# A fused macaron block (expert layer, attention, expert layer): routing ahead of the shared experts, gates applied inside the experts, folded value weights, per-step semaphores, and three shared blocks moved forward

**Profiler page.** The page is one execution under the profiler, slowest core; times in us unless marked ns, Lnnn a source line. Parts: engine busy times, 40 slices in busy tenths (PEclk is TensorE's granted clock), DMA queues, the critical chain, the costliest instruction groups (busy, mean ns, idle before and its releaser), DMA issues. The chain is left out here.

```text
span 1100.2 us, 19732 instructions
## 1 busy us (share of the span) xinstructions
PE 911.3 (83%) x5226; PEld 695.1 (63%) x5226; DVE 712.3 (65%) x2690; ACT 634.1 (58%) x1836; POOL 590.9 (54%) x625
## 2 busy tenths in 40 slices
PE   3777775399999996589999999960699999996997
PEld 2666664287878885245555555540488887874886
DVE  3897875355556553467999999874255555553676
ACT  3765652165556654488888888840355555553332
POOL 1577777365656654200566666577366665554222
PEclk9898887599999998699999999975699999998999
DMA  7411111223233322201212210011133223222454
GB/s 215 130 52 51 51 54 49 61 83 86 83 83 85 88 83 73 76 28 31 65 52 73 67 55 32 30 44 60 52 88 85 82 85 84 78 83 75 115 167 140
DMA packets 114509, 84.59 MB, mean 77 GB/s; under 512 B 15202, under 2 KB 105444, under 8 KB 114404
## 3 DMA queue, kind: packets, MB, share of 16 engines
q1 hardware_dynamic: 95808, 47.89, 16.3%
q0 software_dynamic: 16896, 34.77, 9.4%
q10 hardware_dynamic: 1700, 0.66, 0.2%
HBM read 42.74 MB, written 40.51 MB: 76 GB/s over the span
## 5 line engine op out<-in xcount | busy, mean ns | idle before, releaser
L796 POOL DMA_INDIRECT results<-arena x272 | 263.0, 967 | 196.4 <-DVE arena L781 194.6
L599 POOL DMA_INDIRECT pairs<-PAY,POS x256 | 255.0, 996 | 131.2 <-issue 78.6
L775 DVE TENSOR_TENSOR H<-bank,SG 128x256 f32<-128x256 f32 x272 | 115.6, 425 | 120.2 <-ACT SG L822 119.5
L874 PEld LDWEIGHTS bank<-WOE,HT 128*128 128x128 f32 x1088 | 147.2, 191 | 49.7 <-issue 44.7
L874 PE MATMUL bank<-WOE,HT 128*128 x1088 | 171.7, 281 | 2.3 <-ACT HT L826 2.3
L822 ACT ACTIVATE SG<-bank 128x256 f32<-128x256 f32 x272 | 104.3, 384 | 93.4 <-PE bank L864 92.8
L826 ACT ACTIVATE HT<-bank 128x256 f32<-128x256 f32 x272 | 104.5, 384 | 83.4 <-PE bank L880 83.3
L786 DVE TENSOR_TENSOR XSL<-bank,XSH 128x128 fp32r<-128x128 f32 x272 | 79.3, 292 | 103.0 <-ACT XSH L830 103.0
L862 PE MATMUL bank<-WEH,XSL 128*128 x272 | 132.7, 488 | 2.9 <-DVE XSL L786 0.2
L885 PE MATMUL bank<-ident,arena 128*128 128x128 f32 x272 | 77.4, 285 | 63.8 <-DMA arena<-pairs 63.4
L830 ACT ACTIVATE XSH<-bank 128x128 fp32r<-128x128 f32 x272 | 74.2, 273 | 70.4 <-PE bank L885 70.2
(11 more groups left out here) (154 smaller groups left out, 1791.2 us busy)
## 6 DMA issues: line engine op xcount, KB each, us to landing
arena<-pairs SPq DMA_DIRECT2D x272, 64.5 KB, 1.9
Y<-results SPq DMA_DIRECT2D x64, 256.0 KB, 3.2
results<-arena POOLq DMA_INDIRECT x272
X<-L_attn_batch SPq DMA_DIRECT2D x16, 256.0 KB, 3.1
pairs<-PAY,POS POOLq DMA_INDIRECT x256, 2.4
out<-X SPq DMA_DIRECT2D x16, 256.0 KB, 3.4
pairs<-pad_rows SPq DMA_DIRECT2D x16, 64.5 KB, 2.9
big<-L_ffn_w_in_eDF SPq DMA_DIRECT2D x1, 1024.0 KB, 5.8
```

What stands on the lines that cost most here:

```text
L599: pool.indirect_dma_start(pairs, bass.IndirectOffsetOnAxis(ap=POS[:, b.buf, j, c:c + 1], axis=0), PAY[:, b.buf, c, j, :], None).then_inc(s ...
L775: st.signals(dve.tensor_tensor(H[:, t.buf % 2, :], bank[2 + t.buf % 2][:, F:2 * F], SG[:, t.buf % 2, :], ALU.mult), k["e_hid"], done + t.i ...
L796: pool.indirect_dma_start(results, bass.IndirectOffsetOnAxis(ap=XS[:, t.buf, D:D + 1].bitcast(U32), axis=0), YO[:, t.buf, :], None).then_i ...
L874: mm = pe.matmul(bank[6 + od.buf % 2][:, 0:D], HT[:, od.buf % 2, c * P:(c + 1) * P], WOE[:, ds(e * FC * D + c * D, D)], start=(c == 0), st ...
```

**Timings so far.**

| what | value |
|---|---|
| time, median of 3 runs | 1098.37 us (1098.05 to 1101.85) |
| the profiled execution | 1101.96 us, span 1100.2 us, granted clock 0.922 |
| busy | PE 911.3, PEld 695.1, DVE 712.3, ACT 634.1, POOL 590.9 us |
| stage 1 | about 0 to 207 us |
| stage 2 (experts) | about 207 to 435 us |
| stage 3 (attention) | about 447 to 778 us |
| stage 4 (experts) | about 780 to 1005 us |
| stage 5 (shared, results, store) | about 1008 to 1098 us |

**Computes.**

```python
def ffn(x):                       # x: 8192 x 128
    scores = x @ router           # 8192 x 8
    gates = sigmoid(top-2 scores, others -inf)       # 8 x 8192
    xe = x[None] * gates[:, :, None]
    h = silu(xe @ w_in_e) * (xe @ w_swiglu_e)        # per expert
    out = sum over experts of h @ w_out_e
    return out + (silu(x @ w_in_sh.T) * (x @ w_sw_sh.T)) @ w_out_sh.T

def attn(x):                      # per sequence, keys in 4 tiles of 128
    q, k, v = x @ Wq.T + bq, x @ Wk.T + bk, x @ Wv.T + bv
    w = softmax within each key tile of q @ k.T / sqrt(128)
    o = sum over tiles of w @ v, divided by (sum of w + 1e-6)
    return o @ Wo.T + bo

x = x + 0.5 * ffn(layernorm(x))
x = x + attn(layernorm(x))
x = x + 0.5 * ffn(layernorm(x))
```

**Patch.**

- Stage 1 begins without waiting for the weights: block 0 of X and the router are loaded first. Block i is routed ahead of its shared expert (in one PE step: transposes and scores of block i+2, ranks of block i+1, up products of block i-1), with four buffers in place of two. Setup of the weights is inside the stage.
- Rows are scattered without the gate; a row has 130 columns in place of 129, the last one being the gate. The expert applies it: as the scale of the Silu and as the scalar of the product `H`.
- Attention: `Wv` is multiplied once by `Wo`, so no projection follows; the product of probabilities and values gives token rows directly, 16 products of 128 columns in place of 4 of 512. The biases take one matmul with two partitions instead of two matmuls. Each of the four steps of a block has its own semaphore. Layernorm's root is an exponential of a logarithm, so that no table is loaded inside. The layernorm before attention moves from DVE to ACT, the adding of expert results from DVE to POOL, up to 12 blocks ahead. Routing runs three blocks behind in place of four.
- After the attention's table, the shared expert of the second layer is done for 3 blocks (`EARLY`), and stage 5 does 13.

The diff, cut to its core:

```diff
@@ scatter: no gate in the payload @@
-            st.signals(dve.tensor_scalar(GATE[:, b.buf, :, :], TNH[:, b.buf, :, :], 0.5, 0.5, ALU.mult, ALU.add), k["gate_done"], n + 1)
...
-                ins = dve.tensor_scalar(PAY[:, b.buf, 0, j, 0:D], XN[:, b.buf, j, :],
-                                               GATE[:, b.buf, j, 0:1], None, ALU.mult)
+                    dve.tensor_scalar(PAY[:, b % RB, :, :, AT_GATE:AT_GATE + 1],
+                                      TNH[:, b % 2, :, :].rearrange("p j c -> p c j").unsqueeze(3),
+                                      0.5, 0.5, ALU.mult, ALU.add).then_inc(k["gated"], 1)
@@ stage 1, PE @@
+                for i in range(-2, NB + 2):
+                    if 0 <= i + 1 < NB:
...
+                        pe_rank(pe, i + 1)
+                    if 0 <= i + 2 < NB:
+                        turn(i + 2)
+                    if 0 <= i - 1 < NB:
+                        up(i - 1, 0)
+                    if 0 <= i + 2 < NB:
...
+                        pe_score(pe, i + 2, XT1[:, (i + 2) % RB, :])
+                    if 0 <= i - 1 < NB:
+                        up(i - 1, 1)
+                    if 0 <= i - 2 < NB:
+                        down(i - 2)
+                    if i == -1:
+                        turn_weights()
+                    if i == 0:
+                        fold_weights()
@@ experts @@
-                            st.signals(dve.tensor_tensor(H[:, t.buf % 2, :], bank[2 + t.buf % 2][:, F:2 * F],
-                                                     SG[:, t.buf % 2, :], ALU.mult), k["e_hid"], done + t.i + 1)
+                            dve.scalar_tensor_tensor(out=H[:, i % 2, :], in0=bank[2 + i % 2][:, F:2 * F], scalar=gate(i),
+                                                     in1=SG[:, i % 2, :], op0=ALU.mult, op1=ALU.mult)\
+                               .then_inc(k["e_hid"], 1)
...
-                            act.activation(SG[:, t.buf % 2, :], bank[2 + t.buf % 2][:, 0:F], ACT.Silu)\
+                            act.activation(SG[:, i % 2, :], bank[2 + i % 2][:, 0:F], ACT.Silu, scale=gate(i))\
@@ attention, PE @@
-                    pe.matmul(bank[2][:, :], V[:, c.buf, g, :], PT[:, g % 2, :], start=(g == 0),
-                              stop=(g == G - 1)).then_inc(k["av_made"], 1)
...
-                        pe_bias(bank[3], 1)
-                        for j in range(BT):
-                            mm = pe.matmul(chunk(bank[3], j), OT[:, j * P:(j + 1) * P], WT4[:, 3, :],
-                                           start=False, stop=(j == BT - 1))
-                        mm.then_inc(k["proj_made"], 1)
+                def attend(b, a):
+
+                    pe.wait_ge(k["v_ready"], b + 1)
+                    pe.wait_ge(p_copied[a], b + 1)
+                    for g in range(G):
+                        mm = pe.matmul(chunk(bank[2], a), PT[:, a % 2, g * P:(g + 1) * P], V[:, b % 2, g, :],
+                                       start=False, stop=(a == BT - 1 and g == G - 1))
+                    mm.then_inc(av_made[a], 1)
@@ attention, DVE @@
+                for i in range(-3, NB + 3):
...
+                dve_table(dve, st, 1)
+                for i in range(-2, EARLY):
+                    dve_shared_step(dve, i, 0, EARLY, KH, KL, SSG, HID)
@@ attention, POOL @@
+                for i in range(-13, NB):
+                    if 0 <= i + 12 < NB:
+                        added(i + 12)
+                    if 0 <= i < NB:
+                        second(i)
+                    if 0 <= i + 13 < NB:
+                        total(i + 13)
+                    if 0 <= i < NB:
+                        scatter(i)
@@ attention, ACT @@
-            act.activation(SD[:, which, :], MV[:, which, :, 1], ACT.Sqrt, bias=eps_c[:, :]).then_inc(k[name], 1)
+                    act.activation(LA[:, :], MA[:, b % 4, :, 1], ACT.Ln, bias=eps_c[:, :]).then_inc(k["a_log"], 1)
...
+                    act.activation(RA[:, b % 4, :], LA[:, :], ACT.Exp, scale=-0.5).then_inc(k["a_rstd"], 1)
...
+                act_shared(act, 0, EARLY, KH, SSG)
@@ stage 5 @@
+                pe_shared(pe, EARLY, NB, KH, KL, HID)
```

More of the change, by code:

```diff
@@ L35, in __init__ @@
     def __init__(self, eng, sem, n=0):
-        self.eng, self.sem, self.base, self.n, self.last = eng, sem, 0, n, None
+        self.eng, self.sem, self.n = eng, sem, n
     def did(self, ins):
@@ L40, in did @@
         self.n += 1
-        self.last = None
         return ins
-    def signals(self, ins, sem, count):
-        ins.then_inc(sem, 1)
-        self.last = sem, count
     def mark(self):
-        return self.last or (self.sem, self.base + self.n)
+        return self.sem, self.n
     def settle(self):
[L53 to L73, removed]
+        self.eng.wait_ge(self.sem, self.n)
 def macaron(nc, batch, wq, bq, wk, bk, wv, bv, wo, bo, router, w_in_sh, w_out_sh, w_sw_sh,
@@ L174, in macaron @@
         PICK = sb("PICK", [P, BT, TOPK, E])
[L175 to L216, removed]
+        POS = sb("POS", [P, RB, BT, TOPK], U32)
         vec = sem("vector_steps")
@@ L234, in macaron @@
         stored = sems("stored", 2)
-        def x_block(b):
[L237 to L244, removed]
+        s_made = sems("s_made", BT)
+        m_ready = sems("m_ready", BT)
+        probs_ready = sems("probs_ready", BT)
@@ new lines, in pe_turn, with pe_score @@
+        def pe_turn(pe, n, pay, to):
+            pe.wait_ge(k["normed"], n + 1)
+            for j in range(BT):
+                mm = pe.transpose(chunk(to, j), pay[:, 0, j, 0:D], ident[:, :])
+            mm.then_inc(k["xt_turned"], 1)
+        def pe_score(pe, n, xt):
+            pe.wait_ge(k["xt_copied"], n + 1)
+            if n:
+                pe.wait_ge(k["topped"], n)
+            for j in range(BT):
+                mm = pe.matmul(bank[1][:, j * E:(j + 1) * E], chunk(xt, j), RT[:, :], start=True, stop=True)
+            mm.then_inc(k["scored"], 1)
@@ L483, in act_payload @@
-        def act_payload(act, b, done):
-            n = done + b.i
-            act.wait_ge(k["gate_done"], n + 1)
-            if due(BT * TOPK * 16 * (done // 2 + b.uses)):
-                act.wait_ge(scattered[b.buf], BT * TOPK * 16 * (done // 2 + b.uses))
-            for j in range(BT):
-                ins = act.activation(PAY[:, b.buf, 1, j, 0:D], XN[:, b.buf, j, :], ACT.Copy,
-                                     scale=GATE[:, b.buf, j, 1:2])
-            ins.then_inc(k["pay1"], 1)
-        def dve_moments(dve, st, b, which, sem_, count):
-            dve.wait_ge(sem_, count)
-            for j in range(BT):
-                st.did(dve.bn_stats(ST[:, which, j, :], tile_of(X, BT * b.i + j).rearrange("p a d -> p (a d)")))
-            return st.mark()
@@ L632, in pe_shared_down @@
-        def pe_shared_down(pe, b, done):
-            n = done + b.i
-            pe.wait_ge(k["hid1"], n + 1)
-            if (done or isinstance(n, int)) and due(n):
-                pe.wait_ge(k["shared_added"], n)
-            for j in range(BT):
-                for c in range(FC):
-                    mm = pe.matmul(chunk(bank[6], j), SHH_T[:, b.buf, c * W + j * P:c * W + (j + 1) * P], WOS[:, c, :],
-                                   start=(c == 0), stop=(c == FC - 1))
-            mm.then_inc(k["down"], 1)
@@ L738, in _, with up @@
-                unrolled(NB, 1, 1, body)
-            @block.gpsimd
-            def _(pool):
-                unrolled(NB, 0, 0, lambda at: pool_scatter(pool, at(0), 0))
-                for s in scattered:
-                    pool.wait_ge(s, BT * TOPK * 16 * NB // 2)
-        def experts(done):
-            first = done == 0
-            ffn = 0 if first else 1
-            with nc.Block() as block:
+                def up(b, c):
+                    if b == 0 and c == 0:
+                        pe.wait_ge(k["prep_done"], 3)
+                    pe.wait_ge(k["xt_split"], b + 1)
+                    if b:
+                        pe.wait_ge(k[f"hid{c}"], b)
+                    for g in range(2):
+                        ps = bank[2 + 2 * c + g]
+                        w = slice(g * F + c * P, g * F + (c + 1) * P)
+                        pe.matmul(ps[:, :], SHL[:, w], XTH[:, b % RB, :], start=True, stop=False)
+                        pe.matmul(ps[:, :], SHH[:, w], XTL[:, b % RB, :], start=False, stop=False)
+                        mm = pe.matmul(ps[:, :], SHH[:, w], XTH[:, b % RB, :], start=False, stop=True)
+                    mm.then_inc(k[f"up{c}"], 1)
@@ new lines, in down @@
+                def down(b):
+                    pe.wait_ge(k["hid0"], b + 1)
+                    pe.wait_ge(k["hid1"], b + 1)
+                    if b:
+                        pe.wait_ge(k["shared_added"], b)
+                    for j in range(BT):
+                        for c in range(FC):
+                            mm = pe.matmul(chunk(bank[6], j), HID[:, b % 2, c * W + j * P:c * W + (j + 1) * P], WOS[:, c, :],
+                                           start=(c == 0), stop=(c == FC - 1))
```

(127 more changed lines are left out.)

1461 lines of the change are left out of this document (759 added, 702 removed).

**Predicted.** The prediction took stage 1 as bound by POOL's scatters, attention by PE and its tail by POOL. Gains of 17 + 16 + 11 + 15 less 8 made 51 us, so 1047 us, range 1025 to 1075.

**After the run.** Run time went up by 1.5%.

The changed kernel took 1114.07 us (median of 10 runs, 1110.23 to 1121.03), the kernel before 1098.86 us (10 runs, 1092.11 to 1101.85). The ratio is 1.0149, with a 95% interval of 1.0121 to 1.0178: the change made the kernel 1.5% slower, where 1047 us had been forecast.

What follows compares the result with a forecast made beforehand.

Steps and rivals of the forecast that it cites:

- The step that failed: Stage 1: POOL's scatters bind it at 1.27 us each; the first starts at 17 to 20 us, saving about 17 us.
- 1.0 us less of PE a block: Attention, bound by PE: projection, biases and value product together save 1.0 us per block, times 16 makes 16 us.
- 11 us from the tail: Attention's tail, where only POOL works: one block less of lag saves its scatters and gate product, about 11 us.
- The mis-sized term: Attention on PE: the value product as 32 passes of 128 columns takes 4.6 us, against 3.9 us for eight wide passes.
- The early shared blocks: Last stage and attention's tail: three shared blocks moved save 15 us, of which 8 us are returned.
- The experts: The expert stages: they should stay as they are.
- The rival path: Attention blocks take 3 us more each and early shared blocks gain nothing: 1118 us; slower by over 0.5% had chance 0.04.

**Why the prediction was wrong.**

**The step that failed** was that stage 1 is bound by POOL's scatters and that an earlier first scatter would be an earlier end, 17 us of gain. Stage 1 lost 62 us instead. The first scatter did come 17.2 us sooner (18.9 us in place of 36.1), but I took the pace after it as given. In the kernel before the positions were ready when POOL came to them (0.9 us of wait from 40 to 180 us). The change rewrote the order of the lists that make them, and I gave that order no term. From 60 to 240 us of the changed kernel POOL waits 61.4 us for positions. The stage was then no longer bound by the scatters.

**The main cause of the slower time** is the order of DVE's and PE's instruction lists in stage 1. Each block is routed there (its experts picked, its rows given places) ahead of its shared expert. DVE adds the down product of block i-2 before it picks block i+2, and PE's down product stands behind the up products, which stand behind the transpose that DVE's layernorm releases. So PE and DVE take turns: one step is the sum of both, 14.6 us on average against POOL's 10.2 us for a block, and the scatters run over 228.5 us in place of 166.3. That it is the order is shown by moving on DVE one product and the add to one step later, with the same instructions in all: a block takes 11.8 us, the last scatter starts 42 us sooner (205.3 in place of 247.4 us), and the kernel takes 1072.57 us in place of 1114.07, a ratio of 0.9772 to the kernel before. With the add alone moved it is 1101.62 us. Some 20 of the 62 us by which the scatters' run had grown stay.

The PSUM page of the Trainium skill (PSUM — Partial Sum Buffer, "Engine vs sequencer instructions") states that the queues of ScalarE, VectorE and GpSimd are strict FIFO and that matmuls start and complete in program order. The trace agrees: in the changed kernel the scores of one block are done on PE at 188.6 us, but DVE, with 2.0 us of idle time meanwhile, takes them up at 193.7, behind the product, the add and a piece of the weights.

**A slow PE clock** has a part in the length of a step, and no run separates it. The granted clock was 0.73 from 60 to 180 us against 0.87 before, and the up products there took 0.53 to 0.62 us each against 0.39 to 0.42. The same products stand in one step of the changed kernel at both levels of the clock, 1.2 GHz and then 2.4:

```profile
185.09 0.63 PE L600 MATMUL bank<-XTL,SHH 128*128 128x512 f32 x1
...
188.81 0.39 PE L600 MATMUL bank<-XTL,SHH 128*128 128x512 f32 x1
```

What the lower level costs can be estimated from such rows: six up products take 2.7 us or 1.5, the scores up to 1.6 us or 0.8, four transposes 0.74 us or 0.44. In a common step (from 86.9 us, 13.7 us long) that makes 1.5 us, in the step from 180.9 us (14.6 us long) 2.0, and in the slow one before it (17.2 us) 3.5. At the higher level all three would still be over POOL's 10.2 us, so the order alone loses pace, but of what a step is over 10.2 us two fifths to half may be the clock. What the moved product and add gave is mostly not the clock: a block fell by 2.8 us, and its up products, scores and transposes by an estimated 1.0 us together (twelve, eight and four times the change of their mean).

Two observations look as if they ruled the clock out, and do not. From 40 to 60 us POOL already waited for positions while the granted clock reads 1.00, but the up products of that stretch took 0.63 us each and followed each other at 0.43 us, the slower pace. And with eight needless matmuls a step the granted clock rose from 0.73 to 0.80 and the time did not fall (1117.25 us), but the useful products became hardly faster (523 to 618 ns on average in place of 534 to 617). Why PE's clock is low in this stage was not tested. The scatters themselves did not get slower with 130 columns: 998 ns on average in place of 996.

**The second part, 17 us,** lies between the last scatter and the first expert tile: the table that tells the experts their tiles, and the trailing shared blocks. With routing ahead of the shared expert, three shared blocks stood behind the last routing on DVE, and the table behind them, so it and the padding rows came after the last scatter (255 to 268 us) and not beside the scatters. With the table moved directly behind the last placing this gap fell from 24.0 to 14.2 us, against 6.9 before, and the kernel took 1108.02 us: the table's place is 9.8 us of it, and the remaining 7.3 us end with the last shared block. Of the 15.5 us by which stage 1 of the kernel with product and add moved (224.8 us) was still behind the kernel before (209.3), this gap is again the larger part: 19.5 us from the start of the last scatter to the first expert tile, against 6.9 before, 12.6 us.

**Attention was right in sign and its gain too small.** I counted 1.0 us less of PE a block and 11 us from the tail. A block went from 16.8 to 14.6 us. In the changed kernel's timeline of PE the same transposes of probabilities (L1220) come again after 14.62 us, and PE waits for nothing in between:

```profile
640.73 0.60 PE L1220 MATMUL bank<-ident,PR 128*128 128x128 f32 x4
641.26 0.50 PE L1226 MATMUL bank<-bias,one 2*128 2x512 f32 x1
...
651.11 2.03 PE L1234 MATMUL bank<-V,PT 128*128 128x128 f32 x16
...
655.35 0.60 PE L1220 MATMUL bank<-ident,PR 128*128 128x128 f32 x4
```

The mis-sized term is the value product. From the start of each group to the next one's, its 32 narrow passes take 3.7 us, not 4.6, and the eight wide ones took 3.7 us too, so the narrower form cost nothing. The projection (0.99 us), its bias pair (0.66) and half of the value bias (0.24) went, the single bias (0.43) came: 1.5 us a block. The other 0.7 us are waits that went: in each block before, PE waited 0.45 us for the first copy of turned probabilities, and shorter times elsewhere. ACT also lost two table loads a block. The page on ScalarE of the Trainium skill (ScalarE: Activation LUTs, "What ACT_TABLE_LOAD costs") gives about 1283 ns for a load, and the trace has the same: 25 loads of 1283 ns from 500 to 700 us before; after, one in that stretch, at the start of the stage.

The stage's 39 us add up so: 15 block distances, of 16.45 us before and 14.27 after between the copies of V, are 33 us; from the last such copy to the start of the last scatter (68.5 us, now 41.7) it is 27 us; the start of the stage is 3 us longer, and from the last scatter to the next experts it takes 22 us in place of 5. Of the 27 us I had 11. A block in the tail now takes POOL 10.9 us in place of 12.3: between its scatters stand two copies (0.2 and 0.6 us) where a copy and the gate product stood (0.6 and 1.0 us, and 0.8 us of issue). One block of lag is gone; the rest was not taken apart.

**The early shared blocks,** three blocks moved from the last stage to the end of attention, gave nothing. The forecast was 15 us gained and 8 returned. The gain was about right, the cost was not: they cost the tail 14.9 us and give the last stage 15.7. Without them the kernel took 1114.63 us. They follow the table on DVE, and by then POOL was nearly done: its last scatter started at 782.0 us, the shared blocks ran from 779.8 to 802.9.

**The experts** were forecast unchanged. In the profiled executions they took 230.1 and 233.3 us in place of 227.7 and 230.3. ACT's Silu with a gate column as its scale took 475 ns in place of 384, DVE's product with the gate 484 in place of 425. PE is busy for 218 us of each stage, so most of the added time was covered. Nor are the 2.4 and 3.0 us shown to be its effect: the six kernels of the experiments have the same expert code, and in them the two stages took 227.3 to 233.7 and 228.1 to 229.8 us, so the second was shorter in each of them than before the change.

**The other side of the forecast came near by luck.** The rival path gave 1118 us, close to the 1114.07 measured, but from attention blocks 3 us longer each. They became 2.2 us shorter, and the loss lay in stage 1, where both paths had a gain of 17 us.

**What to carry to other kernels.**

With fixed instruction lists, work per engine does not give the pace of a pipelined stage. Follow one loop around: from the instruction that feeds the bound engine back through every instruction that stands ahead of it on each engine, until it closes on itself one step earlier, and compare that sum with the bound engine's time for a step. What is not needed for the next step (here the shared expert's product and add, and the trailing blocks ahead of the table) belongs behind what is.

Filling an idle stretch gains only if the work can start when the stretch starts. Here it started when POOL was nearly done.

**What the runs showed of the hardware that was not expected.**

- Narrow f32 passes are no slower than wide ones here: 32 passes of 128 columns, each with its own weight load, took 3.7 us of a block, and so did 8 passes of 512 columns.
- A scale read from a column, in place of a constant, adds 91 ns to a 128x256 activation (384 to 475 ns), and a third operand adds 59 ns to the DVE product (425 to 484 ns).
- Eight needless matmuls in each step raised the busy time of PE from 110 to 132 of 180 us and the granted clock only from 0.73 to 0.80, and hardly sped up the useful products (523 to 618 ns on average in place of 534 to 617). In the step at 180 us, six up products took 2.7 us behind waits of 2.9 and 2.5 us, and six of the same shape, later in the same step and without a wait, 1.5 us.
- A granted clock of 1.00 in a stretch did not mean the faster pace: from 47 to 54 us of the changed kernel the up products followed each other at 0.43 us, as they did at a granted clock of 0.50 (184 to 187 us), and not at 0.23 us.
